# A graph network on one core: small operands of the vector engine moved from SBUF to PSUM in two layers

## The edit

Both layers get one more PSUM tensor, `psP`; layer 1 gets a second one for `sumb`. In layer 1 the triangle, the ones and the bias are copied there once, and `share`, `sumb` and the layer norm's row sums and inverse roots are written there each group. In layer 2 the keys of the edges' own nodes are copied there once, and `best` and the layer norm's row sums and inverse roots are written there each group. What reads them is otherwise as before; the other layers are not altered, but for the way in which the keys are handed to `equal_keys`.

```diff
--- before.py
+++ after.py
@@ -238,9 +238,13 @@
 class Norm:
 
 
-    def __init__(self, nc, M, sb, sem, n):
+    def __init__(self, nc, M, sb, sem, n, small=None):
         self.nc, self.M, self.n = nc, M, n
-        self.total, self.ssq, self.root, self.rstd = (sb(k, [P, n]) for k in ("total", "ssq", "root", "rstd"))
+        self.ssq, self.root = (sb(k, [P, n]) for k in ("ssq", "root"))
+        if small is None:
+            self.total, self.rstd = (sb(k, [P, n]) for k in ("total", "rstd"))
+        else:
+            self.total, self.rstd = small[:, 0:n], small[:, n:2 * n]
         self.diff, self.sq, self.normed, self.h = (sb(k, [P, n, F]) for k in ("diff", "sq", "normed", "h"))
         self.centred, self.squared, self.summed, self.rooted, self.scaled, self.h_ready = (sem(k) for k in NORM_SEMS)
 
@@ -805,11 +809,9 @@
         den = sb("den", [P, 2 * G])
         den1 = sb("den1", [P, 2 * G])
         inv = sb("inv", [P, 2 * G])
-        share = sb("share", [P, 2 * G, SLOTS])
         num = sb("num", [P, 2 * G, SLOTS, F])
         half = sb("half", [P, 2 * G, 2, F])
         sumn = sb("sumn", [P, 2 * G, F])
-        sumb = sb("sumb", [P, 2 * G, F])
         attr = [sb(f"attr{u}", [P, G, F]) for u in range(2)]
         hT = sb("hT", [P, 3, P])
         hidden = sb("hidden", [P, 2, P])
@@ -826,6 +828,12 @@
         psH = ps("psH", [P, 2, P])
         psV = ps("psV", [P, G, F])
         psM = ps("psM", [P, P])
+        psP = ps("psP", [P, 2 * P + 4 * G + 2 * G * SLOTS + F])
+        lower, ones = psP[:, 0:P], psP[:, P:2 * P]
+        lo = 2 * P + 4 * G
+        share = psP[:, lo:lo + 2 * G * SLOTS].rearrange("p (a q) -> p a q", q=SLOTS)
+        bias0 = psP[:, lo + 2 * G * SLOTS:]
+        sumb = ps("sumb", [P, 2 * G, F])
 
         x_in = [sem(f"x_in{u}", True) for u in range(2)]
         state_in = [sem(f"state_in{j}", True) for j in range(G)]
@@ -834,7 +842,7 @@
         attr_free, attr_clear = sem("attr_free"), sem("attr_clear")
         keys_in = {k: [sem(f"keys_{k}_in{u}") for u in range(2)] for k in ("src", "dst")}
         keys_free = sem("keys_free")
-        norm = Norm(nc, M, sb, sem, 2 * G)
+        norm = Norm(nc, M, sb, sem, 2 * G, psP[:, 2 * P:2 * P + 4 * G])
         gaps_ready, fade_ready, at_ready = sem("gaps_ready"), sem("fade_ready"), sem("at_ready")
         hT_psum, hT_ready = sem("hT_psum"), sem("hT_ready")
         hidden_psum, hidden_ready, out_ready = sem("hidden_psum"), sem("hidden_ready"), sem("out_ready")
@@ -1014,7 +1022,7 @@
                 s.sync()
                 s.done(nc.vector.tensor_tensor(sumn[:, :, :], half[:, :, 0, :], half[:, :, 1, :], ALU.add))
                 s.sync()
-                s.done(nc.vector.tensor_tensor(sumb[:, :, :], sumn[:, :, :], along(M.bias0[:, :], 2 * G), ALU.add))
+                s.done(nc.vector.tensor_tensor(sumb[:, :, :], sumn[:, :, :], along(bias0, 2 * G), ALU.add))
                 s.sync()
                 s.done(nc.vector.tensor_tensor(M.at(None, g), M.at(None, g), sides(sumb[:, :, :]), ALU.add))
                 s.sync()
@@ -1028,14 +1036,14 @@
                     for j in range(G):
                         at = one_col(G * g + j)
                         s_last = nc.vector.scalar_tensor_tensor(
-                            hits[:, G * n + j, :], keys[k][:, u, j, :], M.key[k][:, at], M.lower[:, :],
+                            hits[:, G * n + j, :], keys[k][:, u, j, :], M.key[k][:, at], lower,
                             ALU.is_equal, ALU.mult, accum_out=M.rank[k][:, at])
                 s.done(s_last)
                 for n, k in enumerate(("src", "dst")):
                     for j in range(1, G):
                         at = one_col(G * g + j)
                         last = nc.vector.scalar_tensor_tensor(
-                            seen[n][j - 1][:, :, :], keys[k][:, u, 0:j, :], M.key[k][:, at], along(M.ones[:, :], j),
+                            seen[n][j - 1][:, :, :], keys[k][:, u, 0:j, :], M.key[k][:, at], along(ones, j),
                             ALU.is_equal, ALU.mult, accum_out=M.before[k][:, at])
                 last.then_inc(keys_free, 1)
 
@@ -1101,6 +1109,8 @@
             nc.vector.sem_inc(keys_free, 2)
             for k in ("src", "dst"):
                 s.done(nc.vector.memset(M.before[k][:, :], 0.0))
+            for to, value in ((lower, M.lower), (ones, M.ones), (bias0, M.bias0)):
+                s.done(nc.vector.tensor_copy(to, value[:, :]))
             s.sync()
             states(0, 0, 0)
             shares(0, 0)
@@ -1214,9 +1224,9 @@
 CROSSED = ((0, 1), (2, 3), (0, 2), (0, 3), (1, 2), (1, 3))
 
 
-def equal_keys(nc, M, name, g, rows, same, cross):
-
-    mine = M.key[name][:, cols(g)]
+def equal_keys(nc, key, g, rows, same, cross):
+
+    mine = key[:, cols(g)]
     nc.vector.tensor_tensor(cross[:, 0:2, :], rows.rearrange("p (h two) k -> p two h k", two=2)[:, 0, :, :],
                             rep(mine.rearrange("p (h two) -> p two h", two=2)[:, 1, :], P), ALU.is_equal)
     for a in range(2):
@@ -1278,7 +1288,6 @@
         MX = [sb(f"MX{u}", [P, 2 * G, SLOTS, W]) for u in range(2)]
         top2 = sb("top2", [P, 2 * G, 2, W])
         top = sb("top", [P, 2 * G, W])
-        best = sb("best", [P, 2 * G, F])
         bases_in = sb("bases_in", [P, NB, F])
         WB2 = sb("WB2", [P, G, F, NB])
         keys = sb("keys", [P, 2, G, P])
@@ -1307,6 +1316,9 @@
         psQ = ps("psQ", [P, 3, G, F])
         psC = ps("psC", [P, G, NB + F])
         psV = ps("psV", [P, G, W])
+        psP = ps("psP", [P, T + 4 * G + 2 * G * F])
+        own_key = psP[:, 0:T]
+        best = psP[:, T + 4 * G:].rearrange("p (a f) -> p a f", f=F)
 
         landed, part_ready = sem("landed", True), sem("part_ready")
         x_in = [sem(f"x_in{u}", True) for u in range(2)]
@@ -1314,7 +1326,7 @@
         types_in = [sem(f"types_in{u}") for u in range(2)]
         keys_free, types_free, ones_ready = sem("keys_free"), sem("types_free"), sem("ones_ready")
         w2_in, w2_ready = sem("bases_in"), sem("bases_weights")
-        norm = Norm(nc, M, sb, sem, 2 * G)
+        norm = Norm(nc, M, sb, sem, 2 * G, psP[:, T:T + 4 * G])
         hT_psum, hT_ready = sem("hT_psum"), sem("hT_ready")
         onehot_ready, CR_psum, CR_ready = sem("onehot_ready"), sem("CR_psum"), sem("CR_ready")
         hats_ready, bases_ready, bases_used = sem("hats_ready"), sem("bases_ready"), sem("bases_used")
@@ -1479,7 +1491,7 @@
                 weigh(g, u, 2)
                 dve.wait_ge(keys_in[u], 16 * (i + 1))
                 wait(dve, sums_ready, g)
-                equal_keys(nc, M, "dst", g, keys[:, u, :, :], same, cross).then_inc(keys_free, 1)
+                equal_keys(nc, own_key, g, keys[:, u, :, :], same, cross).then_inc(keys_free, 1)
                 weigh(g, u, 3)
                 dve.wait_ge(gate_ready, g + 1)
                 s.sync()
@@ -1489,6 +1501,7 @@
                 dve.wait_ge(V_ready, g + 1)
 
             s.done(nc.vector.memset(WB2[:, :, :, :], 0.0))
+            s.done(nc.vector.tensor_copy(own_key, M.key["dst"][:, :]))
             nc.vector.memset(V[:, :, :], 1.0).then_inc(ones_ready, 1)
             dve.wait_ge(ones_ready, 1)
             dve.wait_ge(w2_in, 16 * G)
...
```

More of the change, by code:

```diff
@@ L1854, in body @@
                 wait(dve, sums_ready, g - 1)
-                equal_keys(nc, M, "dst", g, keys[:, u, :, :], same[g % 2], cross[g % 2]).then_inc(keys_free, 1)
+                equal_keys(nc, M.key["dst"], g, keys[:, u, :, :], same[g % 2], cross[g % 2]).then_inc(keys_free, 1)
                 norm.sum_squares(dve, g)
@@ L2008, in edges @@
                 wait(dve, sums_ready, g - 1)
-                equal_keys(nc, M, "src", g, keys[:, u, :, :], same[g % 2], cross[g % 2]).then_inc(keys_free, 1)
+                equal_keys(nc, M.key["src"], g, keys[:, u, :, :], same[g % 2], cross[g % 2]).then_inc(keys_free, 1)
                 norm.sum_squares(dve, g)
```

## The computation

```python
h = jnp.maximum(_layernorm(x, axis=-1), 0.0)
x = x + _L0_gnn_ref(h, ...)      # spline convolution with softmax over edges
h = jnp.maximum(_layernorm(x, axis=-1), 0.0)
x = x + _L1_gnn_ref(h, ...)      # layer 1
h = jnp.maximum(_layernorm(x, axis=-1), 0.0)
x = x + _L2_gnn_ref(h, ...)      # layer 2
...
# layer 1
    e_feat = jnp.concatenate([x[rol], x[col], edge_attr], axis=-1)
    h = jax.nn.relu(e_feat @ W1 + b1)
    v = h @ W2 + b2
    x_cand = jax.ops.segment_max(v, col, num_segments=num_nodes)
    return jnp.maximum(x_cand, x[:, -v.shape[-1]:])
# layer 2
    c = w_comp[etype]
    xb = jnp.einsum('ei,bio->ebo', x, weight)      # x = h[src], y = h[dst]
    msg = jnp.einsum('eb,ebo->eo', c, xb)
    ...
    a = jnp.tanh(jax.nn.relu(jnp.sum(x_hat * y_hat, axis=-1) / scale))
    nei = jax.ops.segment_sum(a[:, None] * msg, dst, num_segments=N)
```

## Baseline

| | |
|---|---|
| time, median of 3 | 4898.0 us (4897.74 to 4898.02) |
| profiled execution, own time | 4901.7 us |
| profiled span | 4899.9 us |
| GpSimd (POOL) busy | 3596.3 us, 73% |
| VectorE (DVE) busy | 3371.7 us, 69% |
| TensorE (PE) busy | 2088.3 us, 43% |
| ScalarE (ACT) busy | 1204.7 us, 25% |

### Its profile

The page is one execution under the profiler, slowest core; times in us unless marked ns, Lnnn a source line. Parts: engine busy times, 40 slices in busy tenths (PEclk is TensorE's granted clock), DMA queues, the critical chain, the costliest instruction groups (busy, mean ns, idle before and its releaser), DMA issues. The chain is left out here.

```text
span 4899.9 us, 35296 instructions
## 1 busy us (share of the span) xinstructions
PE 2088.3 (43%) x7610; PEld 1477.2 (30%) x7610; DVE 3371.7 (69%) x9504; ACT 1204.7 (25%) x2584; POOL 3596.3 (73%) x3174
## 2 busy tenths in 40 slices
PE   1366656672222122224766666444444243333330
PEld 0133323331111111112444444344443233333320
DVE  3477777884555655556777777588888577777775
ACT  0122222331222222221222222222222122222222
POOL 7577777545777777776777777677777688888865
PEclk7677787875555555555667776655555555555555
DMA  7622222222333333332333333355555354455548
GB/s 300 248 80 80 79 78 79 78 85 72 100 93 98 101 89 101 100 89 54 64 64 65 65 65 64 67 139 139 139 140 137 79 125 101 104 120 113 112 92 331
DMA packets 396081, 530.44 MB, mean 108 GB/s; under 512 B 248681, under 2 KB 281498, under 8 KB 381146
## 3 DMA queue, kind: packets, MB, share of 16 engines
q1 hardware_dynamic: 108746, 283.12, 17.1%
q0 software_dynamic: 166208, 97.04, 15.4%
q10 hardware_dynamic: 120912, 148.02, 9.4%
HBM read 337.20 MB, written 190.72 MB: 108 GB/s over the span
## 5 line engine op out<-in xcount | busy, mean ns | idle before, releaser
L1251 POOL DMA_INDIRECT sums<-e_part,sum_at x392 | 631.8, 1612 | 166.3 <-issue 114.3
L1229 PE MATMUL e_psV<-e_V,e_same 128*128 128x33 f32 x1176 | 313.6, 357 | 369.7 <-ACT e_part L1966 324.1
L1385 PE MATMUL e_psB<-e_WB,e_hT 128*128 128x512 f32 x392 | 321.3, 916 | 238.6 <-DVE e_prod L1449 238.5
L1229 PEld LDWEIGHTS e_psV<-e_V,e_same 128*128 128x128 f32 x1176 | 271.4, 281 | 435.3 <-issue 322.8
L287 PE MATMUL e_psT<-ident,e_h 128*128 128x128 f32 x294 | 105.1, 425 | 670.2 <-ACT e_h L1802 309.0
L1231 PE MATMUL e_psV<-e_V,e_cross 128*128 128x33 f32 x1764 | 390.1, 356 | 0.0
L586 PE MATMUL e_psX<-e_WB,e_hT 128*128 128x425 f32 x392 | 261.1, 759 | 257.7 <-DVE e_prod L725 234.5
L1251 POOL DMA_INDIRECT square_sums<-e_part,square_at x196 | 315.8, 1611 | 72.7 <-issue 58.5
L287 PE MATMUL e_psT<-ident,H 128*128 128x128 f32 x98 | 33.7, 447 | 772.0 <-ACT H L280 772.0
L1231 PEld LDWEIGHTS e_psV<-e_V,e_cross 128*128 128x128 f32 x1764 | 357.3, 281 | 0.0
L499 POOL DMA_INDIRECT softmax<-e_new,softmax_at x196 | 193.7, 988 | 181.0 <-DVE e_new L717 130.5
(11 more groups left out here) (308 smaller groups left out, 7882.6 us busy)
## 6 DMA issues: line engine op xcount, KB each, us to landing
H<-softmax ACTq DMA_DIRECT2D x33, 1632.0 KB, 9.2
softmax<-H SPq DMA_DIRECT2D x1, 53312.0 KB, 144.7
e_nA<-maxes ACTq DMA_DIRECT2D x33, 1584.0 KB, 8.9
maxes<-zeros SPq DMA_DIRECT2D x49, 1056.0 KB, 6.1
sums<-zeros SPq DMA_DIRECT2D x49, 528.0 KB, 5.2
e_keys<-keyT_src SPq DMA_DIRECT2D x98, 256.0 KB, 3.6
e_keys<-keyT_dst SPq DMA_DIRECT2D x98, 256.0 KB, 3.6
d_S<-square_sums SPq DMA_DIRECT2D x17, 792.0 KB, 8.6
```

The source lines that it names most:

```text
L1229: last = nc.tensor.matmul(psV[:, j, :], same[:, j, :], V[:, j, 0:width], start=True, stop=j == G - 1)
L1251: nc.gpsimd.indirect_dma_start(out=sums, out_offset=rows_at(at, G * g + j), in_=part[g % 2][:, j, :], in_offset=None, compute_op=ALU.add). ...
L1385: nc.tensor.matmul(psB[j % 2][:, :, :].rearrange("p f b -> p (f b)"), hT[:, 0, :], WB2[:, j, :, :].rearrange("p f b -> p (f b)"), start=Tr ...
```

## On the chip

About level: a run takes 0.2% less time than it did.

| | before | after |
|---|---|---|
| time, median of 20 | 4898.16 us (4891.93 to 4901.95) | 4888.82 us (4883.01 to 4895.42) |
| profiled span | 4899.9 us | 4885.9 us |
| GpSimd busy | 3596.3 us | 3551.2 us |
| VectorE busy | 3371.7 us | 3373.2 us |
| layer 1, first to last `e_top` reduction (48 periods) | 1164.6 to 2200.5: 1035.9 us | 1166.3 to 2198.2: 1031.9 us |

The ratio is 0.998, interval 0.9974 to 0.9986. GpSimd is 45 us less busy, and the kernel is 9 us shorter. A period is the time from one group to the next.

The account below looks back on a forecast made before the run. Layer 1 was taken to be held by VectorE's run before the second maximum, layer 2 by GpSimd's issues. From 4898 us, 9 us for the gather and 2 us for the layer norm came off: 4887 us, range 4874 to 4899.

Parts of the forecast that it names:

- gather term: Layer 2, the gather beside the key comparisons: 1.13 us falls to 0.94 us, 0.19 us in each of 49 groups, 9 us.
- norm term: Layer 2, GpSimd issues beside the layer norm: smaller stretchings shrink by an estimated 0.04 us a group, 2 us in all.
- Layer 1 gives nearly nothing: Layer 1: 0.71 us a group saved before the second pair's scatter only lengthens its wait for VectorE's second maximum, about 0 us.
- The price of the rival in layer 1: If layer 1 followed GpSimd, 0.71 us x 49 would give 35 us more, 4852 us; the wait spoke against it.
- The way to the slower side: Layer 1: about 20 VectorE PSUM operations a group each 0.02 us longer, 20 us, 4907 us; slower by over 0.2% had chance 0.13.

## Looking back

### Why the prediction was right, and where its steps missed

**The main cause.** The kernel became 9.3 us faster (4898.16 to 4888.82 us), mainly because in layer 2 the key comparisons of VectorE no longer hold up the gather that GpSimd issues beside them. That gather took 1.13 us before and 0.94 us after; GpSimd's issues follow one another there without waiting for anybody, so the 0.19 us a group shortened the layer from 834.1 to 826.6 us. With the keys of layer 2 in PSUM and nothing else of the change, the kernel took 4891.19 us against 4898.54 us and the layer 826.1 us: this one part is the gain of layer 2 entire. Where the comparisons and the gather met at the same moment in both kernels, the gather took 1.12 to 1.14 us with the keys in SBUF and 0.94 to 0.95 us with them in PSUM.

The Trainium skill, page "SBUF — State Buffer", section "Who interferes with whom", says that a VectorE instruction with two SBUF inputs contends with a GpSimd instruction that reads SBUF, and one with at most one SBUF input outside the two-port modes does not. The trace agrees: beside the same comparison the issue took 1.13 us with both inputs in SBUF, and 0.94 us with one in PSUM. The same section of the Trainium skill infers that a `tensor_tensor` does not stall a DMA issued by GpSimd, since writing the descriptors needs the write side only. The measurement speaks against that for these gathers, whose row numbers lie in SBUF: the comparisons are `tensor_tensor`, and they cost the issue 0.19 us.

**The size: near, with some luck.** The prediction added 9 us for the gather and 2 us for the layer norm. The two kernels' profiles differ by 7.5 us in layer 2, 0.16 us a group, where one pair of gathers had given 0.19; the layer norm gave nothing; and with the part of layer 1 alone the median was 2.2 us lower, which is within the noise. A gather term somewhat too large, a norm term that did not come and 2 us of layer 1 or of chance gave 9.3 us against the 11 of the sum.

**Layer 1 gives nearly nothing: right.** The prediction read from the scatter's 0.51 us of idle time, against the usual 0.30 us, that GpSimd already waited for VectorE's second maximum. After the change GpSimd's busy time between 1250 and 2150 us fell by 29.3 us and the idle time before the scatters rose by 27.3 us. With the change in layer 1 alone the kernel took 4896.38 us, ratio 0.9995 (0.9986 to 1.0004), which can't be told from no change. The period was held by a run of VectorE work of 11.6 us between the two maxima, followed by about 10 us in which GpSimd issues the second pair's two scatters, two gathers by destination row and two gathers of old maxima, and the last of these lands. Each of those six issues took 0.95 to 1.00 us in the mean before the change and as much after it, so on this chain there was no stretched issue to shorten; the stretched scatter lay beside VectorE's run.

**The proof that the wait swallowed it.** With the second maximum put ahead of the softmax shares, the kernel before took 4855.51 us and the changed one 4835.68 us. In most groups GpSimd then no longer waited for VectorE, and the change shortened layer 1 by 10.3 us (990.3 to 980.0 us), where with the old order it gave no more than two executions differ by (4 us).

**The term for the layer norm in layer 2: missed.** The prediction added 0.04 us a group, 2 us, for issues stretched beside the layer norm. With the keys alone in PSUM layer 2 took 826.1 us, with the norm's operands and the best rows there as well 826.6 us: nothing came of it. The scatters' mean went from 1587 to 1582 ns, the destination gathers' from 945 to 949 ns. The total was still near, as this term was small.

**The price of the rival in layer 1: missed.** The prediction said that 35 us more would come if layer 1 followed GpSimd. Once it did, with the maximum formed earlier, the change gave 10 us there. The stretched 1.70 us scatter belonged to the old order of work; with the maximum moved, the scatters' mean was 1044 ns before any operand was moved. A stretching priced in one order does not carry over to another.

**The way to the slower side: did not come.** PSUM operands were feared to cost VectorE 0.02 us each. Between 1250 and 2150 us the accumulating comparison of 128x128 went from 345 to 341 ns, that of 128x384 from 611 to 606 ns, and the product of 128x1024 from 1225 to 1220 ns. Results written to PSUM took a little more: the sum with the bias, which reads the bias from PSUM too, 429 instead of 425 ns, the row sums 427 instead of 420 ns.

**What stays open.** Whether layer 1 gained the 4 us that the two profiles differ by: the kernel with only layer 2's keys moved shows 3.9 us less in layer 1 too, which it does not touch, and the one with only layer 1's part moved shows 1.2 us less. The median period of layer 1 speaks for a small gain: 21.63 us before, 21.61 us with only the keys moved, 21.55 us with only layer 1's part and 21.53 us with the whole change. The shorter VectorE operations would account for some of it, but no run here isolates them.

### What to carry to other kernels

When one engine's issues are stretched by another, first find what the issuing engine waits for next: an idle time just above the usual one (0.51 against 0.30 us here) says that a faster stream will only wait longer. Move the small operand where the issuing engine waits for nobody, and first look at the order of work: one line moved in layer 1 gave 43 us, all the operands moved gave 9 us, and both together 63 us (4898.54 to 4835.68 us). Do not multiply a stretching by the number of groups in another schedule, as the meetings of the two engines change with it.

### What the runs showed of the hardware

Relief at one place brought a meeting at another. In layer 1 with the change, the issue beside `e_half` and `e_sumn` (sums of VectorE behind the product, each with both inputs from one SBUF tile) took 1.38 us, and the destination gathers' mean rose from 987 to 1050 ns.

What this meeting costs hung on which of the two began first. With the change made in layer 1 alone, this gather began before `e_half` in some groups, as in this one (timeline), and took 1.00 us:

```profile
1840.59 1.00 POOL L891 DMA_INDIRECT e_ST<-softmax,node_dst  x1 [0.31 <-issue]
1840.72 0.69 DVE L1021 TENSOR_TENSOR e_half<-e_num 128x512 f32<-128x512 f32 x1
```

In that kernel, between 1250 and 2150 us, it took 0.97 to 1.00 us in the 13 groups in which it began first, and 1.23 to 1.39 us in the 29 in which `e_half` did.

The hold-up also goes the other way. In layer 1, with the change made there alone, a one-input VectorE operation of 8 values a partition met an issue of GpSimd (timeline):

```profile
1837.99 0.99 POOL L902 DMA_INDIRECT maxes<-e_new,max_at  x1 [0.31 <-issue]
...
1838.57 0.40 DVE L1013 TENSOR_SCALAR e_den<-e_den 128x8 f32<-128x8 f32 x1
```

Before the change it met such an issue too, and was not held up:

```profile
1534.38 0.99 POOL L894 DMA_INDIRECT maxes<-e_new,max_at  x1 [0.30 <-issue]
1534.63 0.17 DVE L1005 TENSOR_SCALAR e_den<-e_den 128x8 f32<-128x8 f32 x1
```

What counts is where in the issue the operation falls. Between 1250 and 2150 us of the kernel before, the operation took 171 to 173 ns in all of its 42 executions, and in 38 of them it began 0.25 us into the scatter's issue. With the change in layer 1 alone it began mostly 0.48 us into it and still took 172 ns; in 11 of 42 executions it began 0.57 us into it and took 394 to 397 ns. The two that began 0.8 us or more into an issue took 172 ns again. With the whole change the held ones were 8 of 42, and the mean was 214 instead of 172 ns. In the group shown above the run between the two maxima took 11.84 us (1831.78 to 1843.62), against 11.60 us in a group of the changed kernel in which nothing was held up (1526.59 to 1538.19).

The Trainium skill, page "SBUF — State Buffer", section "Who interferes with whom", says that `tensor_scalar` can enter modes that take both ports, and that whoever issues first holds them for its whole instruction while the other waits. The trace agrees for the operations that began 0.57 us into the issue: the one shown ended with it, at 1838.97 and 1838.98 us. It does not agree for those that began 0.25 or 0.48 us into it and ran their 172 ns inside it, so here the issue did not hold VectorE up over its whole length.

A last point is small: operands from PSUM made two-input VectorE operations 4 to 5 ns shorter (345 to 341, 611 to 606, 1225 to 1220 ns), and results to PSUM 4 to 7 ns longer (425 to 429, 420 to 427 ns).
